# A group norm's statistics taken another way, and its shift moved, in a fused non-local block

## What was changed

z is stored with its mean already taken off: the mean comes from sums of y, taken as by-products of the multiplication that makes y, weighted by column sums of Wz that are made once, and it goes into the bias with which z is read out. The variance is then a mean of squares: ScalarE squares z with a running sum, except for four tiles of the last image, which VectorE squares. The shift that is added behind the scaling is the norm's own bias alone. For the last image this bias is added to the residual rows ahead of the variance, by GpSimd for four rows and ScalarE for the other four, and nothing follows the scaling but the store. The last image's z rows 0 to 3 go to a tile of their own over the memory of w_hi; the last four scalings of image 14 move from ahead of the z reads to between them. In image 0 the sums of the first operands on VectorE are put in another order.

```diff
+        def z_row(b, m):
+            return z_last[:, m, :] if isinstance(b, int) and b == NB - 1 and m < SET else z_sb[:, m, :]
...
@@ SyncE, body and tail
+                if first:
+                    sp.wait_ge(rowsum_ready, 1)
+                    for i, buf in enumerate((fin_0, fin_1)):
+                        sp.dma_start(buf[:, :, :], wzt_v[:, 2 * i:2 * i + 2, :]).then_inc(wzt_landed, 16)
...
             for n in range(MZ):
-                sp.wait_ge(fin_done, MZ * LAST + n + 1)
+                sp.wait_ge(fin_scaled, MZ * LAST + n + 1)
                 sp.dma_start(out_v[LAST, :, ROWS[n], :], (fin + last_fin)[n]).then_inc(out_landed[n % NFIN], 16)
@@ TensorE, t_group
-                    if stat_bank is not None and k == 2:
-                        stat_means(b - 1, stat_bank)
-                    if stat_bank is not None and k == 4:
-                        stat_squares(b - 1, stat_bank)
+                    if squares_bank is not None and k == 5:
+                        stat_squares(b - 1, squares_bank)
+                    if mean_bank is not None and k == 2:
+                        stat_mean(b - 1, mean_bank)
@@ ScalarE
+            def squares(b, j, tiles=range(SET)):
+                half = 0 if j in (2, 5) else 1
+                for i in tiles:
+                    m = i if j in (2, 6) else SET + i
+                    act.wait_ge(z_read, z_read_at(b, j) + i + 1)
...
+                    nc.scalar.activation(squared[:, :], z_row(b, m)[:, half * HALF:(half + 1) * HALF], ACT.Square,
+                                         accum_out=square_part[:, 8 * half + m:8 * half + m + 1]).then_inc(z_squared, 1)
...
-                    nc.scalar.activation(row, row, ACT.Identity,
-                                         bias=shift_b[:, m:m + 1]).then_inc(fin_done, 1)
-                    if last:
-                        continue
+                    nc.scalar.activation(row, row, ACT.Identity, bias=gnb[:, m:m + 1]).then_inc(fin_done, 1)
...
             def body(b, odd, last=False):
+                if not first:
+                    squares(b - 1, 6)
                 split_x(b, 1, 2)
...
-                    finish(b - 1, 4, MZ)
...
+                    if last:
+                        finish(b - 1, j + 1, j + 2)
+                    if j in (5, 6):
+                        squares(b, 2, (2 * j - 10, 2 * j - 9))
                 if not last:
                     y_split(b + 1, 0, 1 - odd)
+                squares(b, 4)
+                if not last:
+                    squares(b, 5)
...
-            finish(LAST, 0, MZ)
+            squares(LAST, 6)
+            act.wait_ge(shifted, NFIN)
+            for n in range(NFIN, MZ):
+                row, m = last_fin[n - NFIN], ROWS[n]
+                act.wait_ge(last_landed[n - NFIN], 32)
+                nc.scalar.activation(row, row, ACT.Identity, bias=gnb[:, m:m + 1]).then_inc(shifted, 1)
@@ VectorE, u_to_w
-                    nc.vector.tensor_tensor(w, banks[(odd, 1 - odd)[h]][i][:, :], w, ALU.mult).then_inc(w_ready, 1)
+                    nc.vector.scalar_tensor_tensor(out=w, in0=banks[(odd, 1 - odd)[h]][i][:, :], scalar=1.0, in1=w,
+                                                   op0=ALU.mult, op1=ALU.mult,
+                                                   accum_out=y_sum_part[:, KY * h + i:KY * h + i + 1]).then_inc(w_ready, 1)
@@ VectorE, statistics (z_stats, image_stats, deviations and bias are taken out)
+            def mean_sum(b):
...
+                nc.vector.scalar_tensor_tensor(out=y_weighted[:, :], in0=y_sum_part[:, :], scalar=1.0,
+                                               in1=wz_colsum[:, :], op0=ALU.mult, op1=ALU.mult,
+                                               accum_out=st[:, 0:1]).then_inc(mean_step, 1)
+                dve.wait_ge(mean_step, 2 * b + 1)
+                nc.vector.tensor_scalar(st[:, 2:3], wz_total[:, :], coef[:, b, 0:1], st[:, 0:1],
+                                        ALU.mult, ALU.add).then_inc(mean_step, 1)
+                dve.wait_ge(mean_step, 2 * b + 2)
+                split_stat(b, 0, st[:, 2:3])
             def mean_done(b, at):
...
+                nc.vector.tensor_scalar(z_bias[:, :], wz_rowsum[:, :], coef[:, b, 0:1], st[:, 1:2],
+                                        ALU.mult, ALU.add).then_inc(z_bias_ready, 1)
+            def last_squares():
+                for i in range(SET):
+                    dve.wait_ge(z_read, z_read_at(LAST, 5) + i + 1)
+                    z = z_sb[:, SET + i, 0:HALF]
+                    nc.vector.scalar_tensor_tensor(out=squared_last[:, i, :], in0=z, scalar=1.0, in1=z,
+                                                   op0=ALU.mult, op1=ALU.mult,
+                                                   accum_out=square_part[:, SET + i:SET + i + 1]
+                                                   ).then_inc(last_squared, 1)
+            def square_sum(b):
...
+                nc.vector.tensor_reduce(st[:, 3:4], square_part[:, :], AX.X, ALU.add).then_inc(var_summed, 1)
+                dve.wait_ge(var_summed, b + 1)
                 split_stat(b, 1, st[:, 3:4])
...
@@ VectorE, body
-                    z_stats(b - 1, 5)
-                    z_stats(b - 1, 6)
-                    image_stats(b - 1)
-                bias(b)
...
-                    scale(b - 1, 4, MZ)
...
+                    if last and j > 2:
+                        scale(b - 1, j + 1, j + 2)
...
-                    if j in (4, 5):
-                        z_stats(b, 2, (2 * j - 8, 2 * j - 7))
-                    if j == 6:
-                        z_stats(b, 4)
-                        if last:
-                            z_stats(b, 5)
...
+            last_squares()
             for i in range(SET):
                 read_z(LAST, 6, i, 1)
-                z_stats(LAST, 6, (i,))
-            image_stats(LAST)
-            deviations(LAST, 0)
+            square_sum(LAST)
             variance(LAST, 0)
             scale(LAST, 0, MZ)
@@ GpSimd, ahead of the last channel_factors
+            for n in range(NFIN):
+                pool.wait_ge(res_landed[n], 16 * LAST * (MZ // NFIN))
+                row, m = fin[n], ROWS[n]
+                nc.gpsimd.tensor_scalar(row, row, gnb[:, m:m + 1], 1.0, ALU.add, ALU.mult).then_inc(shifted, 1)
             channel_factors(LAST)
```

More of the change, by code:

```diff
@@ L114, in rbf_nonlocal_block @@
         s2_raw, s4_raw = sums_b[:, 0:KB, :], sums_b[:, KB:KX, :]
+        with nc.sbuf_tensor("z_last", [P, SET, HW], FP32) as z_last:
+            pass
         w_hi = sb("w_hi", [P, SLICES, 2 * CP], FP32R)
+        with nc.sbuf_tensor("squared_last", [P, SET, HALF], FP32) as squared_last:
+            pass
         w_lo = sb("w_lo", [P, SLICES, 2 * CP], FP32R)
@@ L140, in rbf_nonlocal_block @@
         coef = sb("coef", [P, NB, 3])
-        ones = sb("ones", [P, P])
+        with nc.sbuf_tensor("ones", [P, P], FP32) as ones:
+            pass
+        squared = sb("squared", [P, HALF])
         ones_r = sb("ones_r", [P, P], FP32R)
@@ L145, in rbf_nonlocal_block @@
         z_bias = sb("z_bias", [P, MZ])
-        stats = sb("stats", [P, MZ * NH, 6])
-        mean_var = sb("mean_var", [P, 2])
+        y_sum_part = sb("y_sum_part", [P, NH * KY])
+        y_weighted = sb("y_weighted", [P, NH * KY])
+        wz_colsum = sb("wz_colsum", [P, NH * KY])
+        wz_total = sb("wz_total", [P, 1])
+        square_part = sb("square_part", [P, MZ * NH + 1])
         st = sb("st", [P, 8])
@@ L152, in rbf_nonlocal_block @@
         scale_a = sb("scale_a", [P, MZ])
-        shift_b = sb("shift_b", [P, MZ])
-        shift_t = sb("shift_t", [P, MZ])
         banks = [[ctx.enter_context(nc.psum_tensor(f"bank_{s}{i}", [P, HALF], FP32))
@@ L213, in rbf_nonlocal_block @@
         z_bias_ready = sem("z_bias_ready")
-        z_stat = sem("z_stat")
-        mv_ready = sem("mv_ready")
+        colsum_ready = sem("colsum_ready")
+        colsum_step = sem("colsum_step")
+        wzt_landed = sem("wzt_landed")
+        mean_step = sem("mean_step")
+        z_squared = sem("z_squared")
+        last_squared = sem("last_squared")
+        var_summed = sem("var_summed")
         st_step = sem("st_step")
@@ L221, in rbf_nonlocal_block @@
         rstd_ready = sem("rstd_ready")
-        shift_ready = sem("shift_ready")
-        ab_ready = sem("ab_ready")
+        shifted = sem("shifted")
+        a_ready = sem("a_ready")
         fin_scaled = sem("fin_scaled")
@@ L232, in rbf_nonlocal_block @@
         sp_waited = sem("sp_waited")
+        def z_row(b, m):
+            return z_last[:, m, :] if isinstance(b, int) and b == NB - 1 and m < SET else z_sb[:, m, :]
         block = ctx.enter_context(nc.Block())
         LAST = NB - 1
-        ST_STEPS = 5
+        ST_STEPS = 2
+        SQUARES = MZ * NH
+        COUNT = CIN * HW
         @block.sync
@@ L319, in body @@
                 first = isinstance(b, int) and b == 0
+                if first:
+                    sp.wait_ge(rowsum_ready, 1)
```

(127 more changed lines are left out.)

## What the kernel has to compute

```python
t = jnp.einsum('oc,bchw->bohw', Wt, x)            # 512 channels
p = jnp.einsum('oc,bchw->bohw', Wp, x)
g = jnp.einsum('oc,bchw->bohw', Wg, x)
# y = sum_k att_k * alpha_k * t**k for k = 0, 1, 2, with att_k = sum_n alpha_k * p**k * g
y = _rbf_kernel(t, p, g)
z = jnp.einsum('oc,bchw->bohw', Wz, y)            # 1024 channels
mu = jnp.mean(z, axis=(1, 2, 3), keepdims=True)
var = jnp.mean((z - mu) ** 2, axis=(1, 2, 3), keepdims=True)
zn = (z - mu) * jax.lax.rsqrt(var + EPS)
return zn * gn_w[None, :, None, None] + gn_b[None, :, None, None] + x
```

## The kernel as it stood

| | before |
|---|---|
| median of 3 runs | 2588.25 us (2587.09 to 2589.66) |
| profiled execution, its own time | 2589.54 us |
| span in its profile | 2587.3 us |
| TensorE busy | 2545.1 us (98%) |
| VectorE busy | 1936.3 us (75%) |
| ScalarE busy | 876.3 us (34%) |
| GpSimd busy | 625.5 us (24%) |

### Its profile

The page is one execution under the profiler, slowest core; times in us unless marked ns, Lnnn a source line. Parts: engine busy times, 40 slices in busy tenths (PEclk is TensorE's granted clock), DMA queues, the critical chain, the costliest instruction groups (busy, mean ns, idle before and its releaser), DMA issues. The chain is left out here.

```text
span 2587.3 us, 34410 instructions
## 1 busy us (share of the span) xinstructions
PE 2545.1 (98%) x11170; PEld 2094.0 (81%) x11170; DVE 1936.3 (75%) x2896; ACT 876.3 (34%) x1295; POOL 625.5 (24%) x447
## 2 busy tenths in 40 slices
PE   8999999999999999999999999999999999999995
PEld 6888888888888888888888888888888888888884
DVE  8876677777667777666867778877887777877787
ACT  4322222222222222222424433344334433344333
POOL 2442234333223333223102210222102221122201
PEclk9999999999999999999999999999999999999997
DMA  3211211111211111111425533454335544355334
GB/s 133 79 49 66 66 49 65 49 49 49 65 63 51 51 47 48 65 65 49 147 74 187 179 131 123 153 195 159 134 118 174 189 144 136 128 182 182 134 139 163
DMA packets 111340, 279.81 MB, mean 108 GB/s; under 512 B 7840, under 2 KB 7840, under 8 KB 111264
## 3 DMA queue, kind: packets, MB, share of 16 engines
q1 hardware_dynamic: 93984, 216.04, 25.3%
q10 hardware_dynamic: 17280, 62.92, 6.0%
HBM read 211.82 MB, written 67.11 MB: 108 GB/s over the span
## 5 line engine op out<-in xcount | busy, mean ns | idle before, releaser
L810 DVE TENSOR_TENSOR split_b<-flat_t,split_b 128x512 fp32r<-128x512 f32 x448 | 407.4, 917 | 331.7 <-ACT split_b L556 331.7
L1243 POOL TENSOR_TENSOR flat_t<-flat_t 128x512 f32<-128x512 f32 x248 | 404.2, 1651 | 780.4 <-DVE split_b L810 742.9
L556 ACT CAST split_b<-flat_t 128x512 fp32r<-128x512 f32 x448 | 279.1, 623 | 867.8 <-PE bank_b L368 428.1
L366 PE MATMUL bank_a<-split_b,split_a 128*128 128x512 f32 x768 | 301.0, 392 | 8.0 <-DVE split_b L810 7.3
L366 PE MATMUL bank_b<-split_b,split_a 128*128 128x512 f32 x768 | 300.4, 391 | 3.8 <-DVE split_a L797 3.2
L367 PE MATMUL bank_a<-split_b,split_a 128*128 128x512 f32 x768 | 299.7, 390 | 0.0
L368 PE MATMUL bank_a<-split_b,split_a 128*128 128x512 f32 x768 | 299.5, 390 | 0.0
L367 PE MATMUL bank_b<-split_b,split_a 128*128 128x512 f32 x768 | 298.9, 389 | 0.0
L368 PE MATMUL bank_b<-split_b,split_a 128*128 128x512 f32 x768 | 298.8, 389 | 0.0
L1271 POOL TENSOR_TENSOR y_raw<-y_raw 128x512 f32<-128x512 f32 x120 | 191.7, 1627 | 321.7 <-DVE y_raw L945 245.4
L633 ACT CAST x_hi<-x_raw 128x1024 fp32r<-128x1024 f32 x128 | 135.0, 1055 | 335.6 <-PE bank_a L368 179.4
(11 more groups left out here) (127 smaller groups left out, 4924.5 us busy)
## 6 DMA issues: line engine op xcount, KB each, us to landing
x_raw<-in_x_dram SPq DMA_DIRECT2D x132, 512.0 KB, 4.0
flat_t<-in_x_dram SPq DMA_DIRECT2D x61, 1024.0 KB, 5.0
fin<-in_x_dram SPq DMA_DIRECT2D x120, 512.0 KB, 5.1
out_dram<-fin ACTq DMA_DIRECT2D x116, 512.0 KB, 4.2
flat_t<-in_x_dram SPq DMA_DIRECT2D x4, 512.0 KB, 9.1
flat_t<-in_wpg_t_dram SPq DMA_DIRECT2D x4, 512.0 KB, 9.9
z_sb<-in_wt_t_dram SPq DMA_DIRECT2D x4, 512.0 KB, 5.1
z_sb<-in_wz_t_dram SPq DMA_DIRECT2D x4, 512.0 KB, 6.7
```

Of the source, the lines that this page charges most:

```text
L366: nc.tensor.matmul(bank, hi_w, hi_x, start=first, stop=False, skip_group_check=resumed)
L556: nc.scalar.copy(b_hi[:, k, :], flat_t[:, 4 * B_FROM[j] + k, :]).then_inc(b_hi_ready, 1)
L810: nc.vector.tensor_tensor(b_lo[:, k, :], flat_t[:, 4 * B_FROM[j] + k, :], b_hi[:, k, :].bitcast(FP32), ALU.subtract).then_inc(b_lo_ready, 1)
L1243: nc.gpsimd.tensor_tensor(d, i0, i1, op).then_inc(b_summed, 1)
```

## Forecast, written ahead of the run

TensorE was taken to bound the kernel, at 98% of the span. Middle images and head counted zero; the last image's order (6.4 us) and shorter tail gave a span of about 2577, 10.2 us less: 2578 us predicted, range 2573.5 to 2583.5.

## Timing with the edit

Change in run time: +0.72%.

The changed kernel takes 2606.77 us (median of 4 runs, 2605.14 to 2608.0) against 2587.8 us before in the same set: ratio 1.0072, 95% interval 1.0054 to 1.0089. It is slower by 0.7%, 19 us; 2578 was forecast, with 2583.5 as the upper end. The profiled executions stand at 2603.0 and 2587.3 us of span, 15.7 us apart.

A forecast was written before the change was run, and what follows sets the result against it.

The forecast's parts named there:

- The middle images: Middle of the images: 16 bn_stats an image leave VectorE for squares on ScalarE, engines have room; counted as nothing.
- The strongest way to end slower: Every image: squares put ScalarE's x casts late, 1 us TensorE wait in 15 images, 2593 us; chance of slower 0.04.
- The last image's order: Last image: image 14's rows behind the z reads remove TensorE's wait (3.3 us) and slow matmuls (3.1 us): 6.4 us.
- The tail: After the last z stage: squares replace bn_stats, factors at about 2563.2 against 2572.6; ScalarE's 1.15 us behind the scalings goes.
- The second route: Tail: row 7 out, residual row into its slot, POOL adds bias ahead of the factors; ends near them, about 2563.2.
- The head at zero: Start of the kernel: the head's new order and the column sums change nothing, within 1.5 us.

## Review

### Why the prediction was wrong

The main cause of the loss is the place of one tiny matmul in TensorE's program. The changed kernel sums the squares over the partitions behind k-step 5 of the t product, the kernel before behind k-step 4. With that one step put back and all else of the change kept, the kernel takes 2581.4 us instead of 2606.8; with the same step made in the kernel before, and nothing else, it takes 2630.7 instead of 2588.7. TensorE's 14 waits on VectorE's y product (11.3 us in the trace) go in the first and come (24.7 us) in the second. The second cause is the order of ScalarE's program in the last image: mended alone, it gives 7.8 us.

The span came out 25.9 us longer than forecast: 18.8 us in images 0 to 14, where nothing was forecast; 14.2 in the z part of the last image, 7.8 longer where 6.4 shorter was forecast; less 4.7 in the tail and 2.4 in the head.

- **The middle images, counted at nothing.** The prediction said that the change only moves work there between engines that have room. This is the step that failed, by 18.8 us. Room on an engine says nothing of the order in which a result is wanted. TensorE was busy without a gap before, but the chain from the sum of squares to the banks of the next t product had only 0.4 to 1.5 us to spare in each of images 1 to 14, 0.9 on average, and the diff moved its start by a k-step, 2.7 us. The shorter chain behind it gave back about 1 us. Its steps were all in the trace of the kernel before: matmul, factors (from VectorE's read of the sum to the first scaling 2.4 us in image 14, 1.5 in the changed kernel), four rows at 1.6 us on ScalarE, t and y product. I listed what was added and removed and did not follow what was moved, though it was a line of the diff, `k == 4` to `k == 5`.
- **The strongest way to end slower: ScalarE's squares put its casts of x late in every image, 2593 us.** The form was right, a wait of TensorE of about 1 us in each image, and the cause was not. TensorE does lose 3.7 us to late parts of x in 12 images, but this goes when the matmul is put back, with every square still there: images 0 to 14 then take 1.4 us less than in the kernel before. So ScalarE's squares cost the middle images nothing that the runs can show. Ending slower had a chance of 4%, far too little for a chain that I had not measured.
- **The last image's order, 6.4 us.** The forecast was that with the rows of image 14 moved behind the z reads TensorE's wait of 3.3 us goes, and the slow matmuls after it. That wait did go, but the z part of the last image grew by 7.8 us; this step failed too. The change moved the rows in VectorE's program. ScalarE shifts the same rows, and its program had each of them ahead of the next cast of y, so it stood 8.5 us twice for a row that VectorE now scaled late, with the cast behind it; TensorE then waited 3.9 us twice, and each time ran at half clock behind it (0.43 us a matmul). With only ScalarE's order mended the kernel went from 2606.8 to 2599.0 us, and the z part from 53.0 to 40.7 us at a granted clock of 1.00. With the late matmul mended too it is 38.0 us, 7.2 below the 45.2 of before: the 6.4 us were there, behind a queue that I had not read. The Trainium skill, "PSUM — Partial Sum Buffer", section "Engine vs sequencer instructions", has the rule: the queues of ScalarE, VectorE and GpSimdE are strictly first in, first out. The trace agrees: the cast starts 0.1 us after the store of the row is issued, at 2557.68.
- **The tail.** From the start of the last z matmul to the end it was 26.4 us before, and 17.9 in the changed kernel. The forecast was 3.8 us less; 8.5 were measured, because TensorE came so late that only the last two of ScalarE's squares stood behind that matmul. With both orders mended seven stand behind it and the tail is 21.9, 4.5 less than before, close to the forecast. There the squares of ScalarE set it, as forecast, but in other terms: eight in a row at 0.82 us each, where I had put ten at 0.75. The second route named, the residual row that loads once row 7 of image 14 is stored, ended 1.25 us before GpSimd starts on the factors, and limits nothing.
- **The head at zero, within 1.5 us.** It gave 2.4 us (1237.7 against 1240.1), and 1.8 to 2.4 us in the trace of every kernel that has its new order. Which of the swapped sums does it was not tried.

With the two orders mended the kernel takes 2574.3 us, 3.7 below the 2578 forecast, 1.9 of it from the head. The sum of what the change removes was therefore sound in size, and it was a sum for another program: for one in which every engine's order follows the move. The range, 2573.5 to 2583.5, was made of doubts about sizes and had none about order.

### What to carry to other kernels

A gapless TensorE is no proof of slack elsewhere. For every instruction that the diff moves in an in-order queue, even one of 0.16 us, measure in the trace how early the end of its chain is, in all periods and not in one (here 0.4 to 1.5 us), and compare it with the shift (2.7 us). A value that lies unused for long, as the sum of squares here for 6.9 us ahead of its matmul, shows that the instruction behind it could stand earlier. When a producer is moved in one engine's program, look up every other engine that handles the same row: what stands behind it in their queues waits too.

### What the runs showed of the hardware

- A short wait of TensorE costs about 0.3 us more than its row, at full clock. The pipelined end of the matmul before it counts as busy, and the first two starts behind it are 0.34 us apart in place of 0.23. Fourteen waits of 11.3 us in the changed kernel delayed the starts by 15.1 us, and 14 of 24.7 us in the kernel before with the matmul one k-step later by 28.5.
- What is late behind the same chain stalls again where the list of TensorE's waits shows nothing: 0.3 us in each of 12 images of the changed kernel, seen as a wait of a weight load for the low part of x. In all, 11.3 us of listed waits went with 20.2 us of time.
- The granted clock fell to its lower level of 1.2 GHz behind both waits of 3.9 us (0.43 us a matmul in place of 0.23), and, in the kernel before with the matmul one k-step later, behind three of its 14 waits of 1.2 to 2.2 us; behind the other eleven, and behind all 14 of up to 1.1 us in the changed kernel, it did not.
- ScalarE's square with a running sum is two instructions, 0.63 and 0.19 us for 512 columns, and the next starts 0.82 us after the one before in a row of them. On VectorE the accumulator read is 0.08 us, and four y products still start 0.67 us apart, as they did without it.
